# Decoder layer with a Mamba mixer on eight cores: the z branch, the second half's convolution and its dt placed beside the first scans, and another order at the end of cross attention, in the gatings and at the first keys

## The chip, the cores and the metric

The kernel runs on eight cores of one Trainium2 chip, one program for all, and no core waits for another. A core has five engines with a queue each, which work in order: TensorE (PE; its weight loads are shown as PEld), VectorE (DVE), ScalarE (ACT), GpSimd (POOL) and SyncE (SP), whose queue starts the transfers from memory. The metric is the time on the device of the slowest core, in microseconds (us), as the median of several runs.

## The reference

`x` is 2 sequences of 512 tokens with 128 channels. One layer, with a layer norm behind each of three branches:

```python
x = layernorm(x + mamba(x))                  # below
x = layernorm(x + cross_attention(x, ctx))   # 16 heads of depth 8; 77 context tokens, masked and causal
x = layernorm(x + ffn(x))                    # gated self-attention with 8 experts, then 8 gated experts

def mamba(x):                                # 256 inner channels, 16 states, dt rank 64
    xs, res = split(x @ W_in)                # the x branch and the z branch
    u = silu(causal_conv(xs, conv_k, 4 taps) + conv_b)   # all channels with all channels
    dt_raw, B, C = split(u @ W_x)
    delta = clip(softplus(dt_raw @ W_dt + b_dt), 0.001, 0.1)
    h[t] = exp(delta[t] * A) * h[t-1] + delta[t] * u[t] * B[t]
    y[t] = sum over states of h[t] * C[t] + u[t] * D
    return (y * silu(res)) @ W_out

def gating(n, sim, gates):                   # twice: for attention's experts and for the MoE's
    logits = normalize(n) @ normalize(sim) - sigmoid(gates)
    # relu; where nothing is left, the two best; softmax over what is open
```

In self-attention queries, keys and values are sums over the experts, each weighted by the token's gate.

## The kernel before

A core has one of the two sequences and one block of 128 of its tokens. It computes the mixer and cross attention for the whole sequence, since the keys and values of self-attention need all tokens, and queries, attention and the MoE for its own block only. The sequence is worked on in two halves of 256 tokens (`hf` 0 and 1), cross attention in four blocks of 128 (`i`, K = 4).

The program is written out by hand: one block for each engine lists its instructions in the order in which it runs them, and semaphores join them. In what follows `x_something(i)` is a step of cross attention for block `i`.

**Start.** SP issues the transfers of x in two halves, the input weights, the convolution weights (`early`, a buffer that is used for decays later), the small inputs and the rest. TensorE transposes x (L408), projects the x branch and the z branch of both halves (L415), convolves (L422: 4 taps, two groups of 128 channels a half), projects to dt, B and C (`project_dbc`, L431), and dt to step sizes (`project_dt`, L444). ScalarE applies Silu to the z branches and the convolutions (L1320, L1324), then loads another function table (L1347) for Exp and Ln, with which the softplus is made: `dt_exp` (L1330), VectorE's `cap` (L933) and `dt_log` (L1335). VectorE takes dt, B and C out of PSUM (`take_dt`, `take_bc`, to L928) and makes delta and delta times u (`step_sizes`, to L960).

**Scans.** 16 units, one for each half and pair of states. For each, TensorE spreads B and C over the partitions (`spread_b` L501, `spread_c` L512), VectorE makes the input product (L1002) and the scan (L1028), ScalarE the decays (L1368, four instructions), a copy of C (`c_take`, L1387) and, in the first half, the last column of the states as the start of the second half (`carry_out`, L1380), GpSimd the product of states and C (L1566), and TensorE adds these up (`add_states`, L524). States have two buffers and decays three, so scan u waits until unit u−2's states have been multiplied and carried out. The second half's step sizes are made between the first half's units.

**Cross attention.** For each block: scores (L618, L621), VectorE's maximum and subtraction (L1134), ScalarE's exponential (L1422), transposes (L641, L643), two copies by ScalarE (L1432, L1435), values (L669, L678), a copy (`out_take`, L1444), the transposes back (`x_back`, L691) and VectorE's finish with the layer norm (`x_finish`, from L1142).

**Gating and keys.** For each half, transposes of the normalized rows (`n_transposes`, L703), logits (L711, L715), some 25 small operations on VectorE, GpSimd and ScalarE, and the gates transposed (`weights_t`, L723). The gates of a pair of experts are spread over the partitions (`spread_weights`, L770), VectorE weighs the rows with them (`weigh`, L1240), and TensorE multiplies by the pair's key and value weights (`keys_values`, L779 and L786), four pairs for each half.

**Fillers.** `fill(where, bank)` issues as many matmuls without use (128x512, L403) as the table `FILL` says for that place, and `warm_up(n, bank)` n such of 128x128 (L397), 60 of them ahead of the first scans.

## Time and profile before

| | before |
|---|---|
| median of 3 runs | 189.69 us (189.29 to 190.12) |
| the profiled execution: its time | 188.56 us |
| its span, first to last instruction, slowest core (core 1) | 186.8 us |
| spans of the eight cores | 184.5 to 186.8 us |
| mean granted TensorE clock of the cores | 0.914 to 0.942 |
| TensorE busy on core 1 | 139.9 us (75%) |
| VectorE | 122.0 us (65%) |
| ScalarE | 69.5 us (37%) |
| GpSimd | 68.9 us (37%) |

A busy share is an average over the stages. The time of an execution is 1.76 us more than its span, since there is something ahead of the first instruction and behind the last. The granted clock is told as a share of TensorE's full speed: 1.0 is 2.4 GHz, and 0.5 is 1.2 GHz.

### The profile page before, as it was taken

The page shows a single profiled execution, that of the slowest core. Times are in us where ns is not written, and L with a number is a line of the kernel's source. Part 1 is how long each engine was busy: PE and PEld are TensorE (multiplying, and loading weights), DVE is VectorE, ACT ScalarE, POOL GpSimd, SP SyncE. Part 2 cuts the span into 40 slices and gives each one's busy share as a digit, 9 for nine tenths or more (in the row PEclk, how much of TensorE's full clock was granted, in tenths as well). Part 3 has the DMA queues.
Part 4 walks back from the last instruction along what each step waited for, and adds up shares of the span by engine and source line. Part 5 has one row for each costly group of instructions (what it writes and reads, how often), then busy time and mean ns, then how long its engine had stood idle before and what let it go on. Part 6 is the DMA issues. An engine that isn't in the chain of part 4 may idle for free.

```text
span 186.8 us, 2475 instructions; the slowest of 8 cores (184.5 to 186.8 us)
## 1 busy us (share of the span) xinstructions
PE 139.9 (75%) x879; PEld 89.1 (48%) x879; DVE 122.0 (65%) x222; ACT 69.5 (37%) x158; POOL 68.9 (37%) x65
## 2 busy tenths in 40 slices
PE   6799893757656676857776779968699389989960
PEld 5588581323222224522326364545278358937650
DVE  0373799999999999999999360864621754024273
ACT  2032878572738665530223423353102022142210
POOL 1058007999775555566531000340150810000231
PEclk9999998799999999999999955999879969999998
DMA  3999910000000000000000000000000000000000
GB/s 65 259 255 271 262 49 0 0 2 2 4 0 0 0 0 0 0 2 0 0 4 0 0 4 0 2 0 4 0 0 0 0 4 0 0 0 0 4 0 16
DMA packets 9518, 5.63 MB, mean 30 GB/s; under 512 B 840, under 2 KB 9173, under 8 KB 9506
## 3 DMA queue, kind: packets, MB, share of 16 engines
q1 hardware_dynamic: 9506, 5.47, 11.4%
q8 instruction: 7, 0.11, 0.3%
q14 instruction: 5, 0.04, 0.1%
HBM read 5.40 MB, written 0.07 MB: 29 GB/s over the span
## 4 chain that ended last, share of the span: by engine, by line
DVE 40%; PE 39%; issue 8%; ACT 4%; POOL 3%; DMA 3%; SPq 1%; DVEq 1%; POOLq 0%
DVE states L1028 18%; DVE ps L1002 11%; PE ps L779 4%; PE ps L403 4%; PE ps L422 4%; PE ps L786 4%; PE ps L669 3%; DMA x<-in_x 3%; PE ps L641 2%; PE ps L678 2%; PE ps L770 1%; PE ps L415 1%; POOL soft L1566 1%; ACT soft L1435 1%; PE ps L618 1%
## 5 line engine op out<-in xcount | busy, mean ns | idle before, releaser
L524 PE MATMUL ps<-prod,const 128*128 128x512 f32 x60 | 31.1, 642 | 8.3 <-POOL prod L1566 8.3
L1566 POOL TENSOR_TENSOR prod<-states,c_rep 128x1024 f32<-128x1024 f32 x10 | 23.5, 2348 | 17.9 <-ACT c_rep L1387 10.4
L1577 POOL TENSOR_TENSOR rstd<-var_eps,minus_half 128x2 f32<-128x2 f32 (+1 forms) x6 | 3.9, 655 | 65.0 <-DVE var_eps L1060 65.0
L1028 DVE TENSOR_TENSOR_SCAN states<-decay,ps 128x1024 f32<-128x1024 f32 x11 | 25.1, 2286 | 1.2 <-DVE ps L1010 1.0
L1002 DVE TENSOR_TENSOR ps<-du,ps 128x1024 f32<-128x1024 f32 x16 | 19.6, 1227 | 1.0
L524 PEld LDWEIGHTS ps<-prod,const 128*128 128x128 f32 x60 | 10.7, 198 | 19.8 <-POOL prod L1566 10.9
L1368 ACT ACTIVATE decay<-delta,neg_a 128x255 f32<-128x255 f32 x44 | 18.6, 495 | 1.0 <-DVE delta L958 1.0
L403 PE MATMUL ps<-pick_bf,ident_bf 128*128 128x512 bf16 x52 | 15.6, 422 | 1.3 <-DVE x2p L1145 1.3
L501 PE MATMUL ps<-bc_parts,sel 96*128 96x256 bf16 x32 | 6.1, 271 | 12.6 <-DVE ps L1002 12.6
L1566 POOL TENSOR_TENSOR prod<-states,xT 128x1024 f32<-128x1024 f32 x5 | 11.7, 2347 | 6.6 <-DVE states L1028 6.6
L501 PEld LDWEIGHTS ps<-bc_parts,sel 96*128 96x128 bf16 x32 | 2.4, 97 | 22.7 <-issue 22.7
L1028 DVE TENSOR_TENSOR_SCAN states<-early,ps 128x1024 f32<-128x1024 f32 x5 | 11.4, 2286 | 0.7 <-DVE ps L1010 0.6
L1387 ACT ACTIVATE c_rep<-ps 128x512 f32<-128x512 f32 x11 | 6.5, 592 | 11.7 <-PE ps L512 11.7
L779 PE MATMUL ps<-prod,w_k 128*128 128x256 f32 x32 | 10.3, 451 | 0.0
L1142 DVE RECIPROCAL xrec<-ps 128x16 f32<-128x16 f32 x4 | 1.0, 255 | 13.1 <-PE ps L691 13.1
L1240 DVE TENSOR_TENSOR prod<-nT,ps 128x512 f32<-128x512 f32 x8 | 5.4, 684 | 6.3 <-PE ps L770 6.3
L786 PEld LDWEIGHTS ps<-w_v,prod 128*128 128x128 f32 x64 | 9.1, 204 | 0.6
L786 PE MATMUL ps<-w_v,prod 128*128 128x128 f32 x64 | 8.8, 283 | 0.0
L1368 ACT ACTIVATE early<-delta,neg_a 128x255 f32<-128x255 f32 x20 | 8.5, 496 | 0.0
L397 PE MATMUL ps<-ones_bf 128*128 128x128 bf16 x94 | 7.1, 245 | 1.0 <-POOL ones_bf L1522 1.0
L403 PEld LDWEIGHTS ps<-pick_bf,ident_bf 128*128 128x128 bf16 x52 | 4.7, 102 | 6.3 <-issue 3.4
L779 PEld LDWEIGHTS ps<-prod,w_k 128*128 128x128 f32 x32 | 6.8, 226 | 1.9 <-DVE prod L1240 0.6
(236 smaller groups left out, 271.7 us busy)
## 6 DMA issues: line engine op xcount, KB each, us to landing
w<-in_L_ffn_w SPq DMA_DIRECT2D x2, 512.0 KB, 8.2
early<-in_L_attn_conv_k SPq DMA_DIRECT2D x1, 512.0 KB, 5.5
w_k<-in_L_ffn_k_proj SPq DMA_DIRECT2D x1, 512.0 KB, 6.7
w_v<-in_L_ffn_v_proj SPq DMA_DIRECT2D x1, 512.0 KB, 8.2
w_q<-in_L_ffn_q_proj SPq DMA_DIRECT2D x1, 512.0 KB, 8.7
w_o<-in_L_ffn_o_proj SPq DMA_DIRECT2D x1, 512.0 KB, 8.3
const<-in_consts SPq DMA_DIRECT2D x1, 258.0 KB, 5.3
x<-in_x SPq DMA_DIRECT2D x2, 128.0 KB, 4.1
```

What stands on the lines that cost most here:

```text
L397: pe.matmul(ps[:, at, 0:P], ones_bf[:], ones_bf[:], start=True, stop=True)
L403: pe.matmul(bank(at), ident_bf[:], pick_bf[:].rearrange("p k t -> p (k t)"), start=True, stop=True)
L422: mm = pe.matmul(ps[:, conv_bank(hf, g), 0:TH], conv_k[:, t, P * g:P * g + P], xsT[:, g, TH * hf + t:TH * hf + t + TH], start=(t == 0), st ...
L501: mm = pe.matmul(ps[:, u % 2, TH * i:TH * (i + 1)], sel32[:, 2 * m + i, :], bc_parts[:, hf, :], start=True, stop=True)
L524: mm = pe.matmul(bank(y_bank(hf)), ident, products_of[u][:, HV * i:HV * (i + 1), :], start=(m == 0 and i == 0), stop=(m == PAIRS - 1 and i ...
L779: mk = pe.matmul(ps[:, K_BANKS[hf], 0:TH], w_k[:, e, :], xe[:, g % 4, i, :], start=(e == 0), stop=(e == E - 1), skip_group_check=True)
L786: mv_ = pe.matmul(ps[:, V_BANKS[hf], P * k:P * (k + 1)], xe[:, g % 4, i, P * k:P * k + P], w_v[:, e, :], start=(e == 0 and k == 0), stop=( ...
L1002: dve.tensor_tensor(d_bu.rearrange("p (n h) t -> p n h t", n=2), du[:, hf].unsqueeze(1).to_broadcast([P, 2, HV, TH]), halves_of(u % 2).uns ...
L1028: dve.tensor_tensor_scan(states[:, u % 2].rearrange("p q t -> p (q t)"), decay[u % 3].rearrange("p q t -> p (q t)"), d_bu.rearrange("p q t ...
L1368: act.activation(decay[u % 3][:, q, 1:], delta[:, hf, h, 1:], ACT.Exp, scale=neg_a[:, h, n:n + 1]).then_inc(s["decay_ready"], 1)
L1387: act.activation(c_rep[u % 3].rearrange("p n t -> p (n t)"), bank(C_BANK), ACT.Copy).then_inc(s["crep_ready"], 1)
L1566: pool.tensor_tensor(products_of[u].rearrange("p (n h) t -> p n h t", n=2), states[:, u % 2].rearrange("p (n h) t -> p n h t", n=2), c_rep ...
```

## The change

**Start.** The convolution weights get a buffer of their own, and their transfer and that of the small inputs go ahead of x's second half in SP's queue; the output weights go behind the context, with a semaphore of their own. TensorE convolves the first half before it projects anything for the second, and the z projections and the second half's convolution come between the first spreads of B and C. ScalarE loads the table for Exp right behind the first half's two Silus. The z branch is copied out of PSUM, and its Silu is done later.

**Scans.** ScalarE goes back to the Silu table between its decays for units 2 and 3, does both of the second half's convolutions, both z branches and the second half's dt there (`second_half`), and loads the other table again. The copy of C of unit 2 comes after the decays of unit 3. The second half's `dt_exp`, `cap`, `take_bc`, `dt_log` and GpSimd's two operations move back by one or two units. The 60 matmuls of `warm_up` ahead of the scans are gone.

**Cross attention, gating, keys.** TensorE, ScalarE and the table of fillers:

```diff
-FILL = {"query0": 0, "S3": 3, "T3": 6, "V2": 2, "V3": 2, "parts0": 2, "norm0": 3, "norm1": 2, "weigh0": 4, "weigh1": 2, "exp": 6, ...
+FILL = {"query0": 0, "S3": 0, "T3": 2, "V2": 0, "V3": 2, "parts0": 0, "norm0": 1, "norm1": 0, "weigh0": 2, "weigh1": 2, "exp": 6, ...
...
             sp.dma_start(w_in[:], a["L0_attn_W_in"]).then_inc(ld["win"], 16)
+            sp.dma_start(conv_k[:], a["L0_attn_conv_k"].rearrange("k i o -> i k o")).then_inc(ld["conv"], 16)
+            sp.dma_start(small[:], a["small"]).then_inc(ld["conv"], 16)
             sp.dma_start(x[:, 1], halves_in(1)).then_inc(ld["x1"], 16)
-            sp.dma_start(conv_k, a["L0_attn_conv_k"].rearrange("k i o -> i k o")).then_inc(ld["conv"], 16)
-            sp.dma_start(small[:], a["small"]).then_inc(ld["conv"], 16)
...
+            def second_half():
+
+                act.preload_act_table_set("silu_and_others")
+                conv_out(1, 0)
+                conv_out(1, 1)
+                gate_branch(0)
+                gate_branch(1)
+                act.wait_ge(s["dbc_psum"], HALVES)
+                act.activation(dt_raw[:, 1, :], ps[0:DTR, dbc_bank(1), 0:TH], ACT.Copy).then_inc(s["dtraw_ready"], 1)
+                act.preload_act_table_set("natural_log_exp_and_others")
...
-                c_take(u)
+                if u == 3:
+                    c_take(2)
+                if u != 2:
+                    c_take(u)
+                if u == 0:
+                    context_take()
                 if 0 <= u - 2 < PAIRS:
                     act.wait_ge(s["scan_done"], u - 1)
                     carry_out(u - 2)
+                if u == 2:
+                    second_half()
                 if u == 3:
+                    dt_exp(1)
+                if u == 5:
                     dt_log(1)
...
                 if i == K - 1:
-
-                    pe.wait_ge(s["x2p_ready"], i)
                     fill("T3", XT_BANK)
...
             x1_transposes(1)
+            x_transposes(1)
             x_query(1)
             x_back(0)
             x_scores(2)
-            x_transposes(1)
             x_values(1)
+            x_back(1)
             x_scores(3)
-            x_back(1)
             x_transposes(2)
+            n_transposes(0)
             x_values(2)
-            n_transposes(0)
+            logits(0)
             x_back(2)
-            logits(0)
             x_transposes(3)
             x_values(3)
             x_back(3)
...
             x_exp(1)
             x1T_take(1)
+            out_take(0)
             query_take(1)
-            out_take(0)
             x_take(1)
             out_take(1)
             x_exp(2)
             x_take(2)
-            out_take(2)
             n_take(0)
             x_exp(3)
+            out_take(2)
             gate_exp(0, KH)
```

The list of TensorE's steps above is that of cross attention, with `T3` the fillers ahead of `x_transposes(3)`.

Three places as the instructions stand on their engines. First TensorE at the start, from the transposes of x's second half on (`xT` is x transposed, `xsT` the x branch, `uT` the convolved and activated branch); before:

```order
L408 MATMUL ps<-const,x 128x128 x2
L415 MATMUL ps<-xT,w_in 128x256 x6
L422 MATMUL ps<-xsT,early 128x256 x12
L453 MATMUL ps<-const,ctx_sb 128x77
L431 MATMUL ps<-uT,w_x 96x256 x2
L422 MATMUL ps<-xsT,early 128x256 x4
L465 MATMUL ps<-sim_sq,ones 128x16
L457 MATMUL ps<-ctxT,x_wk 128x77
L458 MATMUL ps<-x_wv,ctxT 77x128
L444 MATMUL ps<-dt_raw,w_dt 128x256 x2
L431 MATMUL ps<-uT,w_x 96x256 x2
L444 MATMUL ps<-dt_raw,w_dt 128x256 x2
```

and now, where L428 is the convolution, L438 `project_dbc`, L447 `project_dt`, L497 and L508 the spreads of B and C:

```order
L408 MATMUL ps<-const,x 128x128 x2
L428 MATMUL ps<-xsT,conv_k 128x256 x8
L415 MATMUL ps<-xT,w_in 128x256 x2
L438 MATMUL ps<-uT,w_x 96x256 x2
L469 MATMUL ps<-sim_sq,ones 128x16
L447 MATMUL ps<-dt_raw,w_dt 128x256 x2
L415 MATMUL ps<-xT,w_in 128x256 x2
L497 MATMUL ps<-bc_parts,sel 128x256 x2
L508 MATMUL ps<-bc_parts,sel 128x256 x2
L415 MATMUL ps<-xT,w_in 128x256 x2
L497 MATMUL ps<-bc_parts,sel 128x256 x2
L456 MATMUL ps<-const,ctx_sb 128x77
```

Eight matmuls of the convolution and then two of the x branch stand ahead of the first projection to dt, B and C, where six matmuls of projections and twelve of the convolution stood.

Second, ScalarE in the scans, from the decays of unit 1 on (`decay` and `early`, now `late`, are the buffers of decays, and `c_rep` and `xT`, now `late`, those of C); before:

```order
L1368 ACTIVATE decay<-delta,neg_a 128x255 x4
L1387 ACTIVATE c_rep<-ps 128x512
L1368 ACTIVATE early<-delta,neg_a 128x255 x4
L1387 ACTIVATE xT<-ps 128x512
L1380 ACTIVATE carry<-states 128x4
L1368 ACTIVATE decay<-delta,neg_a 128x255 x4
L1387 ACTIVATE c_rep<-ps 128x512
L1380 ACTIVATE carry<-states 128x4
L1335 ACTIVATE soft<-soft 128x512
```

and now, from the copy of C of unit 1 on (L1401 is decays, L1413 `carry_out`, L1420 `c_take`):

```order
L1420 ACTIVATE c_rep<-ps 128x512
L1401 ACTIVATE late<-delta,neg_a 128x255 x4
L1413 ACTIVATE carry<-states 128x4
L1381 ACT_TABLE_LOAD
L1344 ACTIVATE uT<-ps,small 128x256 x2
L1339 ACTIVATE zT<-zT 128x512 x2
L1387 ACTIVATE dt_raw<-ps 64x256
L1388 ACT_TABLE_LOAD
L1401 ACTIVATE decay<-delta,neg_a 128x255 x4
L1420 ACTIVATE late<-ps 128x512
L1420 ACTIVATE c_rep<-ps 128x512
L1413 ACTIVATE carry<-states 128x4
```

Between the carry of unit 0 and the decays of unit 3 stand two table loads, four activations and a copy; the carry of unit 1 is behind them.

Third, TensorE in the gating of the second half, from the spread of pair 2's gates on (`nrm` is transposed by L703, `nT` and `nsq` go into the logits); before:

```order
L770 MATMUL ps<-rwT,sel 128x256 x2
L779 MATMUL ps<-prod,w_k 128x256 x2
L786 MATMUL ps<-w_v,prod 128x128 x4
L770 MATMUL ps<-rwT,sel 128x256 x2
L403 MATMUL ps<-pick_bf,ident_bf 128x512 x2
L703 MATMUL ps<-const,nrm 128x128 x2
L779 MATMUL ps<-prod,w_k 128x256 x2
L786 MATMUL ps<-w_v,prod 128x128 x4
L711 MATMUL ps<-simn,nT 128x8 x2
L715 MATMUL ps<-ones,nsq 128x1 x2
L779 MATMUL ps<-prod,w_k 128x256 x2
L786 MATMUL ps<-w_v,prod 128x128 x4
```

and now, where L711 is `n_transposes`, L719 and L723 the logits, L731 `weights_t`, L778 the spread, L787 and L797 keys and values:

```order
L778 MATMUL ps<-rwT,sel 128x256 x2
L711 MATMUL ps<-const,nrm 128x128 x2
L787 MATMUL ps<-prod,w_k 128x256 x2
L778 MATMUL ps<-rwT,sel 128x256 x2
L719 MATMUL ps<-simn,nT 128x8 x2
L723 MATMUL ps<-ones,nsq 128x1 x2
L797 MATMUL ps<-w_v,prod 128x128 x4
L787 MATMUL ps<-prod,w_k 128x256 x2
L797 MATMUL ps<-w_v,prod 128x128 x4
L787 MATMUL ps<-prod,w_k 128x256 x2
L797 MATMUL ps<-w_v,prod 128x128 x4
L731 MATMUL ps<-ident_bf,rw_parts 24x128 x2
```

The transposes stand behind one pair's keys and values instead of two. Between them and the logits are one pair's keys and a spread, where one pair's keys and values were, and between the logits and `weights_t` are now two and a half pairs instead of one.

## Rows read from the trace of the kernel before

**Rows 1.** Page of core 1: VectorE's busy tenths and granted clock in 40 slices; two groups.
```profile
DVE  0373799999999999999999360864621754024273
...
PEclk9999998799999999999999955999879969999998
...
L524 PE MATMUL ps<-prod,const 128*128 128x512 f32 x60 | 31.1, 642 | 8.3 <-POOL prod L1566 8.3
...
L501 PE MATMUL ps<-bc_parts,sel 96*128 96x256 bf16 x32 | 6.1, 271 | 12.6 <-DVE ps L1002 12.6
```

**Rows 2.** Timeline of core 1, start: start us, us, engine, line, what, [idle before].
```profile
3.18 0.50 SPq L363 DMA_DIRECT2D small<-in_small  x1
...
10.67 5.35 PE L422 MATMUL ps<-xsT,early 128*128 128x256 f32 x24
...
14.32 0.47 ACT L1324 ACTIVATE uT<-ps,small 128x256 f32<-128x256 f32 x1 [1.19 <-PE ps L422]
...
15.92 1.04 PE L431 MATMUL ps<-uT,w_x 128*96 128x256 f32 x4
...
18.83 0.42 DVE L928 TENSOR_TENSOR bc_parts<-ps,bc_parts 32x256 bf16<-32x256 f32 x1
...
22.11 0.42 DVE L933 TENSOR_SCALAR soft<-soft 128x512 f32<-128x512 f32 x1
```

**Rows 3.** Page, DMA issues: what, count, KB each, us to landing.
```profile
small<-in_small SPq DMA_DIRECT2D x1, 37.0 KB, 6.6
```

**Rows 4.** Timeline of core 1, table load to second scan.
```profile
19.22 1.28 ACT L1347 ACT_TABLE_LOAD   x1
...
20.52 0.23 ACT L1348 ACTIVATE exp_a<-small 128x32 f32<-128x32 f32 x1
...
25.07 1.71 ACT L1368 ACTIVATE decay<-delta,neg_a 128x255 f32<-128x255 f32 x4 [1.03 <-DVE delta L958]
...
26.68 0.57 ACT L1387 ACTIVATE c_rep<-ps 128x512 f32<-128x512 f32 x1
...
27.00 2.29 DVE L1028 TENSOR_TENSOR_SCAN states<-decay,ps 128x1024 f32<-128x1024 f32 x1
...
30.65 2.29 DVE L1028 TENSOR_TENSOR_SCAN states<-decay,ps 128x1024 f32<-128x1024 f32 x1
```

**Rows 5.** Timeline of core 7, cross attention to the first weighting.
```profile
103.58 0.43 PE L669 MATMUL ps<-soft,v_diag 128*32 128x128 f32 x8 [1.05 <-ACT soft L1435]
...
110.55 1.44 DVE L1134 TENSOR_TENSOR xp<-ps,xs_max 128x1232 f32<-128x1232 f32 x1
...
115.16 0.26 DVE L1142 RECIPROCAL xrec<-ps 128x16 f32<-128x16 f32 x1 [3.16 <-PE ps L691]
...
120.91 1.21 ACT L1422 ACTIVATE xp<-xp 128x1232 f32<-128x1232 f32 x1
...
125.36 1.59 PE L641 MATMUL ps<-const,xp 128*128 128x128 f32 x8
...
132.54 0.69 DVE L1240 TENSOR_TENSOR prod<-nT,ps 128x512 f32<-128x512 f32 x1 [0.66 <-PE ps L770]
```

**Rows 6.** Chain that ended last on core 7: start us, us, what.
```profile
122.93 2.63 PE ps L403 x6
...
133.95 1.82 PE ps L403 x4
...
138.37 1.06 PE ps L779 x4
...
139.43 0.89 PE ps L786 x8
...
140.64 0.54 PE ps L403 x2
...
149.03 0.30 PE ps L723 x2
...
151.87 1.71 PE ps L779 x4
```

More of the change, by code:

```diff
@@ L276, in decoder_layer @@
         pair_of_head = cst("pairhead").rearrange("p (m h) -> p m h", h=2 * GH)
-        CTX, SIM = 4, 7
+        CTX, SIM = 6, 6
+        SIM_AT = 448
         def xs_bank(hf):
@@ L464, in gate_columns @@
                 pe.wait_ge(s["u_ready"], HV)
-                pe.matmul(ps[:, SIM, 0:2 * E], ones[:], sim_sq[:].rearrange("p n e -> p (n e)"), start=True,
+                pe.wait_ge(s["fills_ready"], 5)
+                pe.matmul(ps[:, SIM, SIM_AT:SIM_AT + 2 * E], ones[:], sim_sq[:].rearrange("p n e -> p (n e)"), start=True,
                           stop=True).then_inc(s["simss_psum"], 1)
@@ L593, in _ @@
                     skip_term(0, u - 1)
+                if u == 0:
+                    project_dbc(1)
+                if u == 1:
+                    project_dt(1)
                 if u in (PAIRS + 3, PAIRS + 4):
@@ L772, in spread_weights, with keys @@
                 mm.then_inc(s["rwb_psum"], 1)
-            def keys_values(g):
+            def keys(g):
                 hf, pair = divmod(g, EP)
@@ L782, in keys_values, with values @@
                     mk.then_inc(s["k_psum"], 1)
+            def values(g):
+                hf, pair = divmod(g, EP)
                 for i in range(2):
@@ L789, in keys_values @@
                 mv_.then_inc(s["xe_used"], 1)
+            def keys_values(g):
+                keys(g)
+                values(g)
             pe.wait_ge(ld["qkv"], 48)
@@ L800, in _ @@
             spread_weights(2)
-            keys_values(1)
+            n_transposes(1)
+            keys(1)
             spread_weights(3)
-            n_transposes(1)
+            logits(1)
+            values(1)
             keys_values(2)
-            logits(1)
             keys_values(3)
@@ L1335, in dt_log @@
                 act.activation(log_dt[:, hf], e_dt[:, hf], ACT.Ln, bias=1.0).then_inc(s["log_ready"], 1)
-            gate_branch(0)
-            gate_branch(1)
             act.wait_ge(ld["conv"], 32)
-            for hf in range(HALVES):
-                for g in range(HV):
-                    conv_out(hf, g)
-                    if (hf, g) == (1, 0):
-                        act.wait_ge(s["ctxT_psum"], 1)
-                        act.activation(ctxT[:], ps[:, CTX, 0:S2], ACT.Copy).then_inc(s["ctxT_ready"], 1)
+            conv_out(0, 0)
```

125 lines of the change are left out of this document (69 added, 56 removed).

## The prediction

> **What bounds the kernel now.** I first read the head of the page [rows 1]. VectorE works nearly without a pause while the 16 scans run, TensorE alternates between bursts and waits, and the clock row shows that its clock falls in the start of the scans and again in the second half of the span. No engine bounds the whole. So I read the span as three stretches, each for the wait that ends last in it.
>
> The start [rows 2, 3]: the first scan cannot begin before VectorE caps the step sizes (22.11) and that waits for an exponential on ScalarE, whose function table is loaded only when both halves' convolutions have been activated (load at 19.22, first exponential 20.52) [rows 4]. The first half's second convolution had its Silu at 14.32 already. So work on the second half stands between the first half and its scan at 27.00.
>
> The scans [rows 4]: one unit follows the other in 30.65 − 27.00 = 3.65, which is VectorE's input product and scan and no wait. ScalarE needs about 2.2 of it (25.07 to the end of the copy at 26.68 + 0.57), so 1.4 a unit is free there.
>
> Cross attention and the first keys [rows 5, 6]: here the chain of waits changes engine every microsecond, and filler matmuls stand in it. From block 0's values (103.58) to the first weighting (132.54) pass 28.96, from there to the second half's gate weights (149.03) 16.49.
>
> **The change, part by part.** I take the start and the scans from core 1, the slowest, and cross attention and the keys from core 7, whose chain holds all these places; no core waits for another here.
>
> *Start, −4.0.* TensorE's first convolution now waits for the second half of x, whose DMA stands behind the convolution weights and the small inputs. The small inputs, the transfer that was third in that row and is as late as x will be, were issued at 3.18 and took 6.6, so 9.8 [rows 2, 3]. The convolution then starts at about 10.2 (0.4 for transposes is an estimate), nearly as before (10.67). From its start to the second Silu are 3.65, and 0.47 for it: 14.3. One projection is in the way, so the B/C projection starts at 14.5 instead of 15.92; its parts were finished 3.33 later (18.83 + 0.42 − 15.92), which gives 17.9. ScalarE loads the exponential's table at 14.3 and not at 19.22: 1.3 for it, then 0.23, a like small op, a copy of 128x512 (0.57 by a row of that shape), and two exponentials of 0.4 each (estimate): 17.6. The cap can start at 18.1 in place of 22.11; from it to the scan are 4.89, the same instructions as now: 23.0 against 27.00. Bounds: TensorE idles ahead of the convolution, and if that leaves it at half clock the 3.65 grow by a factor of 1.6 (keys below: 1.71 against 1.06), so +2.2: −1.8. An x that lands half a microsecond sooner gives −4.5.
>
> The z branch's two projections, the 60 warm-up matmuls and the other convolution move to where TensorE waits for the step sizes; I cost them at nothing, since it has about 5 us there. Without that cover the two projections alone would cost 2.1 (1.04 each, by the B/C projection's row, which has as many matmuls of that width). On SP's queue the output weights go behind the context; they are read after the first half's eight scans, some 30 us later. VectorE's mask operations, now ahead of the first dt copy, are six small ones that end before the B/C projection does (15.5), and the second half's cap, B/C parts and GpSimd's two operations move by one or two units, with step sizes due only before scan 8: nothing for these.
>
> *A new wait in the scans, +2.4.* What left the start must be done by ScalarE between the first scans, in one piece behind unit 2's decays: a table load, two convolution Silus, two z Silus, the second half's dt copy and the load back. From the start of unit 0's decays I count: two units of 2.1, the context copies 0.4, decays of unit 2 1.71, a carry 0.2, load 1.32, two Silus 0.94, 1.1 for TensorE's B/C projection (1.04) with both z Silus of 0.57 beside it, a copy 0.4, load 1.32, decays of unit 3 1.71, copy 0.57, spread 0.5, copy 0.57, carry 0.2: 15.3 (context copies, carry, dt copy and spread are estimates from the rows of like shape). The carry of unit 1, queued behind all of it, frees the buffer that scan 3 writes. Scan 3 is due 27.00 − 25.07 + 3 × 3.65 = 12.9 after the same point. So VectorE waits 2.4 once; what is late next (GpSimd's product of unit 2) has two units of slack. Bounds: 1.8 if the estimates are all 0.1 too long, 3.5 if the second z Silu comes after the projection and the spread waits too.
>
> The row prices a table switch at 1.32: the load at 19.22 took 1.28 and the next activation began 0.02 after it [rows 4]. The Trainium skill, "ScalarE: Activation LUTs", section on what ACT_TABLE_LOAD costs, adds to a load of about 1283 ns a drain of about 1380 ns, some 2.66 us a switch. The load agrees with this trace, the drain does not show in it. By the page the new wait would be 5.2 and the sum 2.8 higher.
>
> *Cross attention, −4.5.* Times from block 0's values at 103.58 [rows 5]. Block 1's transposes now go ahead of block 2's scores, which puts these 1.3 later (such transposes took 1.59 at half clock, and no more than 1.1 at full): block 2's subtraction ends at 9.7 and not at 8.4 (110.55 + 1.44). But block 1's finish no longer sits behind block 3's scores and their three fillers; it follows that subtraction directly, 9.7 and not 11.6 (115.16). Block 3's exponential came 5.75 behind it (120.91): 15.4, ended 16.7. Its transposes started at 21.8 (125.36), since six fillers of 2.63 stood ahead that waited for block 2's finish [rows 6]; now two, without that wait: 17.5 to 18.1. From there to the weighting 7.18, less two fillers of about 0.27 each (two took 0.54): 24.1 to 24.7 against 28.96. I take −4.5. Bounds −5.5, if the values come forward too, and −2.5, if the moved transposes make scores 3 or block 2's back transposes as late as before.
>
> *Gating, −3.9* [rows 6]. The second half's gating chain starts with its transposes. Ahead of them go away: values and keys of pair 1 (1.06 + 0.89), a spread of 0.32 (to 140.64), two fillers of 0.54, and two of the four fillers that took 1.82: together 3.7. Behind them, keys 1 and a spread (1.4) stand before the logits in place of keys and values (1.95): a further 0.4, of which the copy of the transposes leaves 0.2. VectorE's part up to 149.03 is the same. Bounds −5.2 (clock full at all four fillers' place) and −2.5 (the keys' inputs come too late for TensorE, which is in order).
>
> *First keys of the last phase, −0.6.* They ran at 1.71 against 1.06 for the same matmuls earlier, behind an idle TensorE [rows 6]. The pairs 2 and 3 now stand right before the gate weights and cover most of that gap. Bounds −1.2 and 0.
>
> Sum: −4.0 + 2.4 − 4.5 − 3.9 − 0.6 = **−10.6**. The profiled execution took 188.56 (its span of 186.8 and 1.76 around it); 178.0 for it. The median of the runs is 1.13 above the profiled one, so **179.0** forecast.
>
> **The rivals.**
> - *All steps at their fast ends* (−4.5, +1.8, −5.5, −5.2, −1.2): 175.1.
> - *The table switch costs what the page says*, 2.7 each and not 1.3: 181.8. Against it is the 20.52 row.
> - *Cross attention and gating give half*: TensorE is in order, and block 2's values and the keys now stand behind transposes and logits that wait for other engines. 4.2 less: 183.3. For it: the chain there goes back and forth between engines, so that the next branch is never far behind.
> - *The start gives only 1.8* (late x, half clock): 181.2. For it: the clock row falls in stretches in which TensorE mostly waits [rows 1].
> - *Slower: TensorE stays at half clock through the scans*, because 60 warm-up matmuls go and nothing keeps it up. A unit needs 31.1/15 = 2.07 for adding states [rows 1], 0.38 for the spread of B (6.1/16) and as much for C: 2.8 of 3.65, and at half speed, by 1.6, 4.6. That is 0.9 a unit more than VectorE, for 16 units 15: 194. It decides from 12 units on. For it: the clock row falls once in the first scans even with the warm-up. Against it: it is back one slice later. The Trainium skill, "TensorE: Matmul & The Clock Gate", section on what is actually happening, says that the throttled state is the default and that activity releases it; by that removing fillers is the risk and dense spreads and sums are the remedy, and the row's recovery agrees.
>
> **How the numbers follow.** About 0.5% is what a measurement of this kernel can tell from no change. Chances: forecast 0.62 (175.5 to 183), fast ends 0.10, page's switch 0.04, half 0.10, start 0.05, slower 0.09, of which 0.02 ends near no change because the clock returns midway. Faster 0.91, same 0.02, slower 0.07. The range **174.5 to 184.5** takes in the first five cases with the bounds of their terms and leaves out the slower one and the tails of the half case, some 0.15.
>
> **What would show it.** First scan at about 23 in the changed profile (if 25 or later, the start step failed); one gap of 2 to 3 on VectorE before scan 3, released by ScalarE, and 3.65 between all others; two table loads of 1.3 amid the scans; block 3's transposes 18 behind block 0's values; second gate weights 12 to 13 behind the first weighting. The clock row at 5 through the scans, or units of 4.5, would prove the forecast wrong, as would a second VectorE gap behind scan 3.

## The result

The changed kernel took 177.96 us in the median of 6 runs (177.28 to 178.82), the kernel before 189.32 (188.33 to 190.12) beside it: a ratio of 0.9389, with a 95% interval from 0.9354 to 0.9424. The forecast was 179.0 against 189.69. Times of the experiments and all ratios leave out executions that count as slow: those in which one die is over 1% longer at a lower granted clock, and those over 1.5% above the kernel's fastest.

The time and the range held, but the terms of the sum did not all hold. Each stage below is the mean of the eight cores in the profiled execution, in us, with lowest and highest in brackets; the first scan is given by the median of the cores, and the end is that of the last computing instruction. The last column is the term, which was worked out on one core.

| stage | before | changed | difference | forecast |
|---|---|---|---|---|
| start to the first scan | 27.4 (25.95 to 28.66) | 24.8 (24.05 to 26.09) | −2.6 | −4.0 |
| first to last scan | 63.50 (63.29 to 63.69) | 66.15 (65.68 to 66.25) | +2.65 | +2.4 |
| last scan to block 0's values | 11.46 | 11.47 | 0 | 0 |
| block 0's values to the first weighting | 29.51 (27.29 to 31.54) | 23.23 (23.22 to 23.25) | −6.3 | −4.5 |
| to the second half's gate weights | 16.69 (16.47 to 17.84) | 13.13 (11.45 to 14.37) | −3.6 | −3.9 |
| from there to the end | 35.37 (35.10 to 36.15) | 33.49 (33.48 to 33.51) | −1.9 | −0.6 |

So start and scans together gave nothing, where 1.6 was forecast, and the stages behind them gave 11.8 where 9.0 was forecast.

**The profile after.** The page of core 2, the slowest: VectorE's busy tenths, the granted clock in 40 slices, and the group of the state sums, which answers to that of [rows 1].

```profile
DVE  0257999939999999999999973967623755025373
...
PEclk9999999579999699999999999999858999999998
...
L523 PE MATMUL ps<-prod,const 128*128 128x512 f32 x60 | 32.2, 663 | 3.3 <-POOL prod L1607 3.3
```

Its clock falls at 31 to 39 and again at 57 to 61 in the first half, and at one place in the second, 123 to 136, where [rows 1] has falls at three. A rival of the forecast had the clock stay down through the scans: it did not, and one state sum takes 663 ns against 642.

The start on core 1, the timeline (start us, us, engine, line, what, idle before and its releaser), against [rows 2, 4]:

```profile
9.93 0.69 PE L408 MATMUL ps<-const,x 128*128 128x128 f32 x2 [1.15 <-DMA x<-in_x]
...
10.41 5.18 PE L428 MATMUL ps<-xsT,conv_k 128*128 128x256 f32 x16
...
16.30 1.03 PE L438 MATMUL ps<-uT,w_x 128*96 128x256 f32 x4
16.34 0.31 DVE L993 TENSOR_TENSOR mask_small<-mask_rest,mask_small 1x77 bf16<-1x77 f32 x1
...
17.36 0.42 DVE L936 COPY dt_raw<-ps 64x256 f32<-64x256 f32 x1 [0.71 <-PE ps L438]
...
19.19 0.42 DVE L945 TENSOR_TENSOR bc_parts<-ps,bc_parts 32x256 bf16<-32x256 f32 x1
...
19.85 0.43 DVE L950 TENSOR_SCALAR soft<-soft 128x512 f32<-128x512 f32 x1
...
24.75 2.29 DVE L1041 TENSOR_TENSOR_SCAN states<-decay,ps 128x1024 f32<-128x1024 f32 x1
```

The second half of x lands at 9.9 (9.8 forecast) and the first convolution starts at 10.41 (10.2 forecast), but its 16 records take 5.18, where 24 took 5.35 before (on the other cores 4.84 to 6.22, on core 4 alone 3.62). The projection to dt, B and C follows at 16.30 instead of 14.5. From there the forecast's distances hold: B/C's parts end 3.31 after it (19.61), and from the cap to the first scan are 4.90 (4.89 before).

The scans on core 1, the chain that ended last (start us, us, what):

```profile
29.07 1.28 ACT L1381
...
30.37 0.85 ACT uT L1344 x2
...
31.26 2.04 PE ps L438 x4
...
33.32 0.38 ACT dt_raw L1387
...
33.71 1.28 ACT L1388
...
35.01 0.03 ACT decay L1401
...
38.27 0.11 ACT carry L1413
```

and scan 3 in VectorE's timeline:

```profile
38.50 2.29 DVE L1041 TENSOR_TENSOR_SCAN states<-decay,ps 128x1024 f32<-128x1024 f32 x1 [2.82 <-ACT carry L1413]
```

These are the pieces that the forecast counted: load, two Silus, the projection, the copy, the load back, and the carry of unit 1 ahead of scan 3. From the start of unit 0's decays (22.83) to scan 3 are 15.7, with 15.3 forecast; scan 3 comes 6.44 behind scan 2, and 2.8 of it is wait. It is the one gap of this kind, but the steps between the other scans are not all 3.65, as the forecast's sign had it: they are 3.65 to 5.41 on core 1, in both kernels, as other operations of VectorE stand between some of them. One of the pieces differs: the projection took 2.04, not 1.04 as in [rows 2]. A switch of tables costs 1.30, as the row had it: 29.07 to 30.37, and 33.71 to 35.01. The Trainium skill, "ScalarE: Activation LUTs", section on what ACT_TABLE_LOAD costs, has about 2.66 us for one, load and drain together. Both switches here speak for the row and against the drain.

Core 1 in half-microseconds: stretch, its length, then busy time and count of PE, PEld, DVE, ACT and POOL, the granted clock, DMA share and GB/s.

```profile
30.00:30.50 0.50, 0.00 (x0) 0.00 (x0) 0.50 (x1) 0.49 (x2) 0.50 (x1) 1.00 0.00 0
...
30.50:31.00 0.50, 0.00 (x0) 0.00 (x0) 0.40 (x2) 0.50 (x2) 0.50 (x1) 0.63 0.00 0
...
31.50:32.00 0.50, 0.50 (x2) 0.36 (x2) 0.50 (x1) 0.50 (x2) 0.50 (x1) 0.50 0.00 0
```

TensorE has nothing to do from 29.1 until the Silus are done at 31.2; the clock goes to 0.50 at about 30.6, and the projection runs at 1.2 GHz.

Cross attention and the first keys on core 7, the chain, against [rows 5, 6]:

```profile
103.72 0.65 PE ps L677 x16
...
113.15 0.17 DVE xrec L1156
...
120.48 0.43 PE ps L403 x2
120.91 0.87 PE ps L649 x8
...
126.95 0.70 DVE prod L1254
...
128.70 1.67 PE ps L787 x4
130.37 1.71 PE ps L797 x8
...
142.23 0.86 PE ps L787 x4
```

From block 0's values: block 1's finish at 9.4 (11.6 before, 9.7 forecast), block 3's transposes at 17.2 (21.8, and 17.5 to 18.1), the first weighting at 23.2 (29.0, and 24.1 to 24.7). The first keys still run at half clock (1.67, and 1.71 for their values), while those behind the second gate weights take 0.86 instead of 1.71.

### The profile page after: what moved, and what is told of

It reads as the page before. It is cut to its first block, busy times and chain, and to the rows that moved or that the text cites. A ratio compares the mean times of both kernels' runs of the same rounds, so it can differ in the third digit from the quotient of the medians.

```text
span 175.6 us, 2332 instructions; the slowest of 8 cores (171.6 to 175.6 us)
## 1 busy us (share of the span) xinstructions
PE 132.9 (76%) x802; PEld 84.9 (48%) x802; DVE 121.9 (69%) x219; ACT 73.8 (42%) x165; POOL 67.3 (38%) x65
## 4 chain that ended last, share of the span: by engine, by line
DVE 35%; PE 30%; issue 12%; ACT 10%; POOL 5%; DMA 4%; SPq 1%; DVEq 1%; POOLq 0%; ACTq 0%
DVE states L1041 13%; DVE ps L1015 7%; DMA x<-in_x 4%; PE ps L787 4%; PE ps L797 3%; PE ps L428 3%; ACT decay L1401 3%; PE ps L677 2%; PE ps L778 2%; PE ps L438 2%; PE ps L649 2%; POOL soft L1607 1%; DVE xs_max L1137 1%; PE ps L885 1%; PE ps L523 1%
## 5 line engine op out<-in xcount | busy, mean ns | idle before, releaser
L523 PE MATMUL ps<-prod,const 128*128 128x512 f32 x60 | 32.2, 663 | 3.3 <-POOL prod L1607 3.3
L1401 ACT ACTIVATE decay<-delta,neg_a 128x255 f32<-128x255 f32 x44 | 18.6, 496 | 0.6 <-DVE delta L975 0.6
L523 PEld LDWEIGHTS ps<-prod,const 128*128 128x128 f32 x60 | 11.3, 204 | 14.3 <-issue 9.6
L497 PE MATMUL ps<-bc_parts,sel 96*128 96x256 bf16 x32 | 6.5, 288 | 13.9 <-DVE ps L1015 13.9
L1607 POOL TENSOR_TENSOR prod<-states,late 128x1024 f32<-128x1024 f32 x5 | 11.8, 2351 | 8.6 <-DVE states L1041 8.5
L497 PEld LDWEIGHTS ps<-bc_parts,sel 96*128 96x128 bf16 x32 | 2.6, 100 | 24.7 <-issue 24.4
L1041 DVE TENSOR_TENSOR_SCAN states<-late,ps 128x1024 f32<-128x1024 f32 x5 | 11.4, 2287 | 0.7 <-DVE ps L1023 0.6
L1420 ACT ACTIVATE c_rep<-ps 128x512 f32<-128x512 f32 x11 | 6.5, 594 | 10.3 <-PE ps L508 10.3
L403 PE MATMUL ps<-pick_bf,ident_bf 128*128 128x512 bf16 x35 | 9.8, 393 | 0.0
L787 PE MATMUL ps<-prod,w_k 128*128 128x256 f32 x32 | 9.5, 424 | 0.0
L797 PEld LDWEIGHTS ps<-w_v,prod 128*128 128x128 f32 x64 | 9.2, 209 | 0.5
L797 PE MATMUL ps<-w_v,prod 128*128 128x128 f32 x64 | 9.4, 294 | 0.0
L428 PE MATMUL ps<-xsT,conv_k 128*128 128x256 f32 x32 | 8.8, 430 | 0.0
L1401 ACT ACTIVATE late<-delta,neg_a 128x255 f32<-128x255 f32 x20 | 8.4, 497 | 0.0
L1464 ACT ACTIVATE xp<-xp 128x1232 f32<-128x1232 f32 x4 | 4.9, 1226 | 7.2 <-DVE xp L1148 7.2
L428 PEld LDWEIGHTS ps<-xsT,conv_k 128*128 128x128 f32 x32 | 6.9, 224 | 1.1
```

The lines of the kernel that those rows point to most:

```text
L403: pe.matmul(bank(at), ident_bf[:], pick_bf[:].rearrange("p k t -> p (k t)"), start=True, stop=True)
L428: mm = pe.matmul(ps[:, conv_bank(hf, g), conv_col(hf, g):conv_col(hf, g) + TH], conv_k[:, t, P * g:P * g + P], xsT[:, g, TH * hf + t:TH * ...
L497: mm = pe.matmul(ps[:, u % 2, TH * i:TH * (i + 1)], sel32[:, 2 * m + i, :], bc_parts[:, hf, :], start=True, stop=True)
L523: mm = pe.matmul(bank(y_bank(hf)), ident, products_of[u][:, HV * i:HV * (i + 1), :], start=(m == 0 and i == 0), stop=(m == PAIRS - 1 and i ...
L787: mk = pe.matmul(ps[:, K_BANKS[hf], 0:TH], w_k[:, e, :], xe[:, g % 4, i, :], start=(e == 0), stop=(e == E - 1), skip_group_check=True)
L797: mv_ = pe.matmul(ps[:, V_BANKS[hf], P * k:P * (k + 1)], xe[:, g % 4, i, P * k:P * k + P], w_v[:, e, :], start=(e == 0 and k == 0), stop=( ...
```

## Experiments

Where a table of stages is told of, it is the means over the cores as above. "Values to weighting" is the stage from block 0's values to the first weighting.

### Where the gain lies: start and scans alone, the rest alone

e1_start_only is the kernel before with the change's start and scans; what stays as before:

```diff
 FILL = {"query0": 0, "S3": 3, "T3": 6, "V2": 2, "V3": 2, "parts0": 2, "norm0": 3, "norm1": 2, "weigh0": 4, ...
...
             convolve(0)
+            project_in(1, 0, xs_bank(1), "xs_psum0")
...
-            warm_up(60, SPARE)
...
+                if u == 2:
+                    second_half()
```

> Kernel before with the change's start and scans alone (transfers, TensorE's, VectorE's, ScalarE's and GpSimd's order up to the last scan, the 60 warm-up matmuls gone); cross attention, gating and the table of fillers as before. Theory, read from the two traces: the first scan comes 2.5 earlier (mean of the cores) and the 16 scans take 2.7 longer, so the time does not move: 189.3, within 0.7. Rival, the prediction's sizes (4.0 gained, 2.4 given back): 187.7.

Measured: 187.5 in two runs, beside 190.18, ratio 0.9868 (0.978 to 0.9957): unclear, and by the time alone nearer to the rival. By the stages it is the theory. The first scan is at 24.3 (mean of the cores) and the scans take 66.36, 2.9 more than 63.50; the sum of the two is 0.2 less than before. Most of what else is less lies in a stage whose program is unchanged: values to weighting reads 28.64 against 29.51, because the slow readings of cores 1, 4 and 6 before (29.95 to 31.54) have no counterpart in it. Such cores come and go with the old order: e10_gate_order below, which has that order too, shows two of them again (30.19 and 31.53).

e2_rest_only is the kernel before with the other parts:

```diff
-FILL = {"query0": 0, "S3": 3, "T3": 6, ...
+FILL = {"query0": 0, "S3": 0, "T3": 2, ...
...
             x1_transposes(1)
+            x_transposes(1)
             x_query(1)
...
             spread_weights(2)
-            keys_values(1)
+            n_transposes(1)
+            keys(1)
```

> Kernel before with the change's cross attention, gating, first keys and table of fillers alone; start and scans as before. Theory: all of the gain is here, so it runs as the changed kernel does, 178.0 within 0.7. Rival, the prediction's sizes: 9.0 gained, 180.3.

Measured: 178.19, ratio 0.939 (0.9324 to 0.9456), the changed kernel's own ratio. The three late stages are the changed kernel's to 0.14 (23.26, 12.99, 33.49). So all that can be measured of the gain is in cross attention, gating, keys and fillers; beside these, start and scans add nothing that these runs can tell.

### Which of these: fillers, orders

e3_fill_only is the kernel before with the new table:

```diff
-FILL = {"query0": 0, "S3": 3, "T3": 6, "V2": 2, "V3": 2, "parts0": 2, "norm0": 3, "norm1": 2, "weigh0": 4, ...
+FILL = {"query0": 0, "S3": 0, "T3": 2, "V2": 0, "V3": 2, "parts0": 0, "norm0": 1, "norm1": 0, "weigh0": 2, ...
```

> Kernel before with the new table of fillers alone (17 fewer), no order changed. Theory: the fillers that stand in the chain go (those of S3 0.76, of V2 0.75, of parts0 0.43, of norm1 0.54, half of weigh0 0.9, and of T3, which wait for block 2's finish anyway, 1.75), but not all in full, since other engines' work then ends last: 3 to 5 gained, 184.3 to 186.3. Rival, fewer fillers let TensorE's clock fall longer: 188 or slower.

Measured: 189.05 beside 190.18, ratio 0.9932 (0.9882 to 0.9983). The rival came nearer. Values to weighting fell to 26.46 (25.56 to 27.84), but the stage from the second gate weights to the end rose from 35.37 to 36.32. The slowest core, core 2, in its chain, on either side of its second gate weights at 148.44:

```profile
133.77 1.71 PE ps L779 x4
135.47 1.71 PE ps L786 x8
...
151.72 1.71 PE ps L779 x4
153.42 1.71 PE ps L786 x8
```

The first pair's keys and values on either side ran at half clock. In the six microseconds behind the second gate weights the granted clock is 0.50 to 0.53 on all eight cores, where before it is 0.72 on six and 0.50 on two (cores 2 and 6). TensorE's wait ahead of these gate weights is 3.22 to 3.24 in both kernels, so the wait is not what differs; why the clock comes back later with fewer fillers is not shown. Of the 3.0 that cross attention gained, the last stage takes back 0.95, and the first scans come about 1 later in this execution (27.23 to 30.65). The time goes by the slowest core, and core 2 has both the longest values to weighting (27.84) and the longest gating (17.05, as core 6).

e9b_ca_order_fill adds the new order of cross attention:

```diff
             x1_transposes(1)
+            x_transposes(1)
             x_query(1)
             x_back(0)
             x_scores(2)
-            x_transposes(1)
             x_values(1)
+            x_back(1)
             x_scores(3)
-            x_back(1)
```

> Kernel before with the new table of fillers and the new order in cross attention, gating and keys in the old order. Theory: block 0's values to the first weighting at 23.2 on every core as in the changed kernel (25.6 to 27.8 with the new table alone), and the second gate weights about 15.5 behind the first weighting, as with the new table alone; time 181.5 to 183. Rival: the order alone does nothing beyond the fillers: 186 or more.

Measured: 182.0 in two runs, beside 189.80, ratio 0.9589 (0.9522 to 0.9657). Values to weighting is 23.27 on every core (23.27 to 23.28). Gating takes 14.88 (14.09 to 15.71), and the last stage 36.16, as slow as with the fillers alone.

e10_gate_order is the kernel before with the new order in gating and first keys, all fillers in place:

```diff
             spread_weights(2)
-            keys_values(1)
+            n_transposes(1)
+            keys(1)
             spread_weights(3)
-            n_transposes(1)
+            logits(1)
+            values(1)
             keys_values(2)
-            logits(1)
             keys_values(3)
             weights_t(1)
```

> Kernel before with the new order in the second half's gating and the first keys alone, all old fillers. Theory: 2 to 2.5 off between the first weighting and the second gate weights (14 to 14.5 in place of 16.5), and up to 1 at the keys behind them, where the clock stays up: 186.5 to 187.5. Rival: TensorE, which is in order, waits longer at the moved steps and nothing is won: 189.

Measured: 185.1 beside 189.80, ratio 0.9742 (0.9686 to 0.9797), a larger gain than the 2.2 to 3.2 expected. Gating 13.90, and the last stage 33.5 on every core. TensorE ahead of the second gate weights on core 7, in the kernel before:

```profile
149.03 0.28 PE L723 MATMUL ps<-ident_bf,rw_parts 128*24 128x128 bf16 x2 [3.22 <-DVE rw_parts L1204]
```

and in this run:

```profile
146.22 0.28 PE L723 MATMUL ps<-ident_bf,rw_parts 128*24 128x128 bf16 x2 [0.58 <-DVE rw_parts L1212]
```

Two and a half pairs of keys and values between the logits and the gate weights keep TensorE at work, and the keys behind them run at 2.4 GHz. With the old order (the kernel before, e1, e3, e9b) this wait is 3.22 to 3.24 on every core and the mean of the last stage 35.3 to 36.3; with the new one (the changed kernel, e2, e10, e4c) it is 0.57 to 0.59 and 33.5, whatever the fillers.

e4c_most_fillers is the changed kernel with 12 of the 17 fillers back:

```diff
-FILL = {"query0": 0, "S3": 0, "T3": 2, "V2": 0, "V3": 2, "parts0": 0, "norm0": 1, "norm1": 0, "weigh0": 2, ...
+FILL = {"query0": 0, "S3": 0, "T3": 6, "V2": 0, "V3": 2, "parts0": 2, "norm0": 3, "norm1": 2, "weigh0": 4, ...
```

> Changed kernel with 12 of the 17 fillers back (those of T3, parts0, norm0, norm1 and weigh0; S3 and V2 stay empty), order as changed. Theory: at full clock 12 fillers of 0.27 are 3.2, of which those ahead of block 3's transposes, the gate weights, the first keys and the second transposes lie in the chain: 2 to 3 slower than the changed kernel, 180 to 181, with block 0's values to the first weighting at 25 instead of 23.2. Rival 1, in the new order the fillers lie beside other engines' work: 178 to 178.5. Rival 2, more fillers hold the clock up and win: 177.5 or less.

Measured: 180.3, ratio 0.9459 (0.9392 to 0.9526), against 0.9389 of the changed kernel in its own runs. No run has all 17 back, so the price of the other five in the new order is not measured. Values to weighting is 24.52 on every core, 1.3 more. But gating takes 12.27 on five of eight cores, where the changed kernel takes 13.0 on as many; on the other three it takes 13.80 to 15.18, so the means are 13.03 and 13.13. The same two microseconds of core 7, in this kernel and in the changed one (columns as above):

```profile
129.00:131.00 2.00, 2.00 (x15) 1.75 (x14) 0.92 (x3) 0.00 (x0) 1.90 (x3) 1.00 0.00 0
```

```profile
129.00:131.00 2.00, 2.00 (x8) 1.73 (x7) 0.78 (x3) 0.00 (x0) 1.90 (x4) 0.50 0.00 0
```

On those five cores the fillers held the clock at the first keys and gave part of their price back there. On the one core on which the changed kernel kept its clock at that place (core 4), gating took 11.45.

### Why the start gave less, and what the scans wait for

The kernels e5, e6, e7 and e8 ran on a chip on which the kernel before took 196.53, some 6 more than elsewhere, so their ratios to it (0.898 to 0.912) say little; they are compared by their times with each other and by their stages with the changed kernel. e12_changed_again is the changed kernel itself on the chip of e11_best.

e7_warm_conv:

```diff
             project_in(0, 0, xs_bank(0), "xs_psum0")
+            warm_up(24)
             x_transposes_in(1)
```

> Changed kernel with 24 matmuls without use on TensorE ahead of the transposes of x's second half, where it waits 1.1 to 2.1 for the transfer. Theory: the first convolution took 5.2 and not 3.6 since TensorE ran at half speed there; with the wait filled it takes 3.6 to 4, and the first scan comes 0.7 to 1.6 sooner (VectorE's mask operations end only at 16.65 and may bound it): 176.8. Rival: the transfers that land in these microseconds slow the convolution, not the clock: 5.2 still, and no difference in time.

Measured: 176.90. The first convolution on core 1:

```profile
10.66 3.62 PE L428 MATMUL ps<-xsT,conv_k 128*128 128x256 f32 x16
```

3.62 on all eight cores, where the changed kernel has 4.84 to 6.22 on seven: it was the clock, and not the transfers, which go on just the same (their DMA share is about 1.0 in both). The first scan comes at 24.15 (median of the cores, 23.90 to 24.78 and one core at 28.78), against 24.81 in the changed kernel's profile: 0.7, not 1.6. The reason stands on VectorE of core 1:

```profile
14.98 1.03 PE L438 MATMUL ps<-uT,w_x 128*96 128x256 f32 x4
...
16.50 0.23 DVE L994 TENSOR_TENSOR mask_small<-mask_rest,mask_small 1x77 bf16<-1x77 f32 x1
...
16.76 0.42 DVE L937 COPY dt_raw<-ps 64x256 f32<-64x256 f32 x1
```

The last mask operation, put ahead of the dt copy by the change, ends at 16.73, and the copy starts right behind it, while the projection that it takes from was done at 16.0. Core 4 of the changed kernel, where the convolution had kept its 3.62 without help, shows the same: its projection began at 13.89, its mask operations ended at 16.10, and the copy began at 16.14. This kernel was not run on one chip with the changed one, so the 176.90 against 177.96 and 177.54 elsewhere is no proof that it is faster.

e5_carry:

```diff
                 gate_branch(1)
+                act.wait_ge(s["scan_done"], 2)
+                carry_out(1)
                 act.wait_ge(s["dbc_psum"], HALVES)
```

> Changed kernel; ScalarE carries unit 1's states out in front of its copy of the second half's dt, in place of behind the decays and copies of unit 3. Theory: that carry is what scan 3 waits for, and then the decays of unit 3 end last: scan 3 at 12.0 behind the first scan instead of 13.75, 1.5 to 1.7 faster, 176.3. Rival: scan 3 waits for the decays or for GpSimd's product all the same: within 0.4 of the changed kernel.

Measured: 176.73. Scan 3 comes 12.04 behind the first scan, as expected, but all 16 take 65.80, only 0.4 less than before the edit. Core 1:

```profile
38.18 2.29 DVE L1041 TENSOR_TENSOR_SCAN states<-decay,ps 128x1024 f32<-128x1024 f32 x1 [1.11 <-ACT decay L1403]
...
40.55 0.84 ACT L1350 ACTIVATE soft<-ps,small 128x256 f32<-128x256 f32 x2 [0.90 <-PE ps L447]
...
41.42 0.43 DVE L950 TENSOR_SCALAR soft<-soft 128x512 f32<-128x512 f32 x1 [0.95 <-ACT soft L1350]
...
43.73 2.29 DVE L1041 TENSOR_TENSOR_SCAN states<-decay,ps 128x1024 f32<-128x1024 f32 x1 [0.28 <-ACT carry L1415]
```

Scan 3 now waits 1.1 for its decays, and scan 4 comes 5.55 behind it in place of 4.24: ScalarE's exponential for the second half's dt waits 0.9 for TensorE, the decays and the carry of unit 2 stand behind it, and VectorE's cap waits 0.95 for the same exponential. ScalarE has its own work to get through at this place, and the wait moves one unit on.

e6_warm_dbc:

```diff
                 if u == 0:
+                    pe.wait_ge(s["kv_ready"], 2)
+                    warm_up(30, SPARE)
                     project_dbc(1)
```

> Changed kernel with 30 matmuls without use on TensorE ahead of the second half's projection to dt, B and C, where it waits 2.1 for ScalarE's Silus. Theory: the projection took 2.0 because the clock fell in that wait; with the clock kept it takes 1.0, and scan 3 comes 0.9 to 1.0 sooner: 177.0. Rival 1: the matmuls themselves delay it, or ScalarE's two z Silus end last anyway: no difference.

Measured: 180.0, the slowest of the four. Core 1:

```profile
31.81 1.10 PE L438 MATMUL ps<-uT,w_x 128*96 128x256 f32 x4 [0.46 <-ACT uT L1346]
...
37.63 2.03 PE L447 MATMUL ps<-dt_raw,w_dt 64*128 64x256 f32 x4
...
39.60 3.78 PE L523 MATMUL ps<-prod,const 128*128 128x512 f32 x4
...
45.09 2.29 DVE L1043 TENSOR_TENSOR_SCAN states<-decay,ps 128x1024 f32<-128x1024 f32 x1 [2.49 <-ACT carry L1415]
```

The projection takes 1.10 (1.05 to 1.10 on all cores) and scan 3 comes 12.82 behind the first scan, both as expected. But now the next stretch runs at half clock: the projection to step sizes 2.03, where the changed kernel has 1.13, and the first four records of state sums behind it 3.78, where the next four have 1.88; scan 4 comes 6.96 behind scan 3, and the scans take 67.33 (mean of the cores). On seven cores the granted clock falls to 0.50 between 36 and 45 us, sooner or later, and the scans take 66.74 to 68.04 there; on core 7 it stays at 1.00, and there they take 65.42, 0.8 less than in the changed kernel. On the seven the half clock was not taken away but put where more of TensorE's work lies on the chain.

e8_all, the three edits together:

```diff
+            warm_up(24)
             x_transposes_in(1)
...
+                    warm_up(30, SPARE)
                     project_dbc(1)
...
+                carry_out(1)
                 act.wait_ge(s["dbc_psum"], HALVES)
```

> Changed kernel with the three edits together (unit 1's carry ahead, 30 matmuls ahead of the second projection to dt, B and C, 24 ahead of the first convolution). Theory: scan 3 is then due by VectorE's own work, the gap of 2.8 falls to 0.3, and the first scan gains 0.7 to 1.6: 3 to 4 faster than the changed kernel, 174 to 175. Rival: the time that is won in the scans is lost at the second half's step sizes, which come no sooner: 176.5 or more.

Measured: 178.88, ratio and time worse than those of e5 and e7 alone. Core 3:

```profile
35.32 2.29 DVE L1044 TENSOR_TENSOR_SCAN states<-decay,ps 128x1024 f32<-128x1024 f32 x1 [0.19 <-ACT decay L1406]
...
37.62 3.60 PE L524 MATMUL ps<-prod,const 128*128 128x512 f32 x4
```

Scan 3 is on time (3.81 behind scan 2), and then four records of state sums take 3.60 and unit 4 takes 7.20, as on cores 0, 2 and 7; on the other four it takes 5.55.

e11_best, with e7's and e5's edits and:

```diff
+                if 3 < u < PAIRS + 2:
+                    act.wait_ge(s["scan_done"], u - 1)
+                    carry_out(u - 2)
                 if u == 3:
                     c_take(2)
...
-                if u == 3:
-                    cap(1)
                 if u == 4:
+                    cap(1)
                     take_bc(1)
```

> Changed kernel with the 24 matmuls ahead of the first convolution, unit 1's carry ahead of the dt copy, the carries of units 2 to 7 ahead of the copies of C, and the second half's cap and GpSimd's operation behind it one unit later; no matmuls ahead of the second projection to dt, B and C. Theory: the carry alone moved scan 3 by 1.7 but the next unit took 5.5, since the carry of unit 2 waited behind a copy of C and VectorE's cap for an exponential; with both out of the way units 3 and 4 take 4.7 and 3.7 and the one with the cap 6.3, the 16 scans 64.6 in place of 66.2, and the first scan comes 0.85 sooner: 2.0 to 2.5 faster than the changed kernel in the same call. Rival: the projection to the second half's step sizes then ends last, 1 faster or less.

> The changed kernel itself, so that the run beside it can be compared on one chip. Both theories: as in its own runs, 178.0 within 0.7, first scan to last 66.2, block 0's values to the first weighting 23.2 on every core.

Measured: 179.7 (ratio 0.9425, 0.9389 to 0.9462) for e11_best, 177.54 (0.9303, 0.9285 to 0.9321) for the changed kernel beside it, so it is 1.2% slower and the theory fell. The first scan did come 1.0 sooner (median of the cores 23.92 against 24.95), but the scans take 68.1 on every core, against 66.18. Core 1, VectorE and GpSimd:

```profile
40.91 2.29 DVE L1042 TENSOR_TENSOR_SCAN states<-decay,ps 128x1024 f32<-128x1024 f32 x1 [1.40 <-ACT carry L1415]
...
43.27 2.46 POOL L1612 TENSOR_TENSOR prod<-states,c_rep 128x1024 f32<-128x1024 f32 x1 [0.61 <-DVE states L1042]
...
43.55 2.47 DVE L954 TENSOR_SCALAR soft<-soft 128x512 f32<-128x512 f32 x1
...
49.14 2.29 DVE L1042 TENSOR_TENSOR_SCAN states<-late,ps 128x1024 f32<-128x1024 f32 x1
```

The second operation of the cap, 128x512 from SBUF to SBUF, takes 2.47 while GpSimd's product runs, and ends 0.3 behind it; it is 2.46 or 2.47 on all eight cores. In the changed kernel the same operation came just ahead of the product:

```profile
41.14 0.43 DVE L953 TENSOR_SCALAR soft<-soft 128x512 f32<-128x512 f32 x1
...
41.21 2.56 POOL L1607 TENSOR_TENSOR prod<-states,c_rep 128x1024 f32<-128x1024 f32 x1 [1.55 <-PE ps L523]
```

It takes 0.43 there, on all eight cores, and GpSimd's product 0.2 more than its usual 2.35. Moving the cap by one unit put it under a product, for 2.0. Without these 2.0 the scans would have taken 66.1 by an estimate, the changed kernel's 66.2. The carry of unit 2 still stands behind unit 4's decays, so scan 4 waits 1.40 for it and comes 5.02 behind scan 3, where 3.7 was expected: what was taken from one wait came back in another.

## Why the prediction was right, and where it was not

**Start: wrong by 1.4 to 1.75.** The failing step is "From its start to the second Silu are 3.65": that was the convolution at full clock. The text named the half clock as a bound (+2.2) and took the other end, for no row of before showed a convolution behind a wait. e7 shows that on core 1 half clock cost it 1.6 (5.18 against 3.62). The step that VectorE's mask operations "end before the B/C projection does (15.5)" was wrong too, by 1.2: they end at 16.65, hidden only since the convolution was late. With e7 they cost 0.7, and the first scan of core 1 is still at 24.15 and not at 23.0. The 24.8 of the changed kernel is nearer to the 25 that the text named as the sign of a failed step than to its 23. Everything around these, the landing of x, the table, 3.33 and 4.89, held to 0.1.

**The new wait in the scans: right** in place, in releaser and nearly in size: 2.8 against 2.4, and 2.65 over all scans. The count was short by the projection at half clock, 1.0, and long by about 0.1 in each of several decays, Silus and copies. (Its pieces as printed add to 15.1, not 15.3; with the 2.18 that the row gives for a unit, and not 2.1, they add to 15.3.) That it is no matter of one carry's place (e5, e11) the text did not say; it spoke of ScalarE's work in one piece, and that is what the runs show.

**Cross attention: right in mechanism, too small by 1.2 on core 7** and by 1.8 over the cores, past its bound of −5.5 on core 7. Each step came (9.4, 17.2, 23.2), the clock held from block 0's values to the weighting on all cores, where before it fell there on seven (0.84 to 0.94; 27.29 on core 2, which kept it, 28.96 to 31.54 on the others). Half of what was missed on core 7 lies in the 6.64 that the forecast left of the 7.18 from block 3's transposes on: it measured 6.04, since these run at full clock now (0.87 in the chain, 1.38 before). Fillers and order do it together: the fillers alone bring 3.0 of it, and the order after them the other 3.2 (e3, e9b). With the order and only five fillers gone it is 5.0 (e4c), so the split depends on which comes first.

**Gating: right in mechanism, −3.4 on core 7 against −3.9.** The rest is the first pair's keys and values at half clock (1.67 and 1.71, where core 7 before had 1.39 and 0.89 behind its four fillers): the stage takes 11.45 on the core without that, 13.06 on core 7.

**Keys of the last phase: mis-sized, −1.6 on core 7 against −0.6.** The term counted the key matmuls alone (1.71 to 1.06). What measured 1.6 less on core 7 is the whole stretch at full clock: keys 1.71 to 0.86, values 1.04 to 0.89, two fillers 0.97 to 0.54 and four small matmuls 0.52 to 0.32.

The sum came out within about 1 by luck: over the cores, the gains of the start (by 1.4) and of the gating (by 0.3) were taken too large and the loss in the scans too small (by 0.25), and against that the gains of cross attention (by 1.8) and of the last keys (by 1.3) were taken too small. The slower rival, TensorE at half clock through the scans, is excluded by the profile after; the rival of a table switch at 2.7 is excluded by two switches at 1.30; that "cross attention and gating give half" is excluded by e2; and the rival in which the start gives only 1.8 by half clock came true in its mechanism, though not in its whole size: the start gave 2.25 on core 1, as the convolution ran at half clock for a part of its time only.

## What to carry to other kernels

Steps that were moved behind a wait ran at half clock here (the convolution 5.18 against 3.62, the second projection 2.04 against 1.10), so a moved matmul is to be priced at both levels. Work put into a gap (e10: keys and values ahead of the gate weights, the wait 3.22 to 0.58) did more here than fillers, which cost their time in the chain. Work that is moved beside a bound engine is free only if the engine that does it has the slack in one piece: here ScalarE had 1.4 in each unit and got near 5 at once, and the wait went from unit to unit when it was pushed. Before an operation of VectorE is moved by one unit, look at what GpSimd does in that unit.

## What the runs showed of the hardware

- VectorE's operation on 128x512 float32 in SBUF took 2.47 beside GpSimd's product (2.46) and 0.43 without it, on all eight cores. The Trainium skill, "Advanced Engine Details and Errata", section on the mode summary of VectorE, says that VectorE's second port to SBUF is shared with GpSimd, and that GpSimd's instructions and VectorE's two-port ones block each other. The trace agrees. The price here is the whole rest of the other's operation.
- On cores 1, 2, 3 and 7 of the changed kernel's profile the granted clock reads 1.00 through the first convolution, which yet took 4.84 to 6.22, as it took 5.16 to 5.30 on cores 0, 5 and 6, whose record shows 0.50 for a part of it. With e7's fillers it took 3.62 on all. The durations were the better witness of the clock there.
- Thirty matmuls in a wait kept the clock for one projection (1.10 in place of 2.04), and on seven of eight cores the fall came some 6 us later (on core 1 2.03 for a projection of 1.13): filling one wait moved the fall to the next. On core 7 it did not come.
